# Attention and mixture of experts in one kernel: the last batch gets an order of its own

### What is the reference?

```python
x = x + attention(layernorm(x), ctx, ctx)     # 8 batches x 256 tokens x 256, 16 heads of 16
x = x + moe(layernorm(x))                     # 2048 tokens, 16 experts of 128, top 2, one shared expert

# attention: the scores are magnitudes of products of Fourier transforms
scores = abs(einsum('bhsd,bhtd->bhst', fft(Q), fft(K))) / sqrt(16)
out = softmax(scores) @ V @ Wo.T + bo

# moe
logits = flat @ router_w.T
topk_scores, topk_idx = top_k(logits + router_bias, 2)
out = sum of the two chosen experts, weighted by softmax(topk_scores)
    + (silu(flat @ sh_gate.T) * (flat @ sh_up.T)) @ sh_down.T
```

### What was edited?

The last batch leaves the common loop and each engine gets a written order for it. The probabilities of its third and fourth pairs of units go to tiles that are idle by then (`k_head`, `ctx_t`, `xn`), so no home is used twice. GpSimd keeps one subtraction of three and then only scatters, with the two layernorms at fixed places; VectorE has seven of eight, and places the first list directly behind the rank matmuls. Shared-expert units take PSUM banks 5, 4, 3 and 2 in turn, where before they shared three banks with all other late units, and two of them move ahead of the last products.

```diff
-LATE_MISC = 3
+BANKS = (6, 7, 5, 4, 3, 2)
+SHARED_BANKS = (2, 3, 4, 5)
+END_BANKS = (0, 1, 2)
...
-CHAIN = [("o3", 7), ("f_h", 6), ("g0", 0), ("f_router", 6), ("f_out0", 7), ("f_out1", 7),
-         ("g1", 0), ("g2", 0), ("f_h", 7), ("g3", 0), ("f_router", 7), ("g0", 1), ("d0", 0), ("rank", 1), ("d1", 0), ("g1", 1), ("g2", 1),
-         ("g3", 1), ("g0", 2), ("d0", 1), ("d1", 1), ("visits", 0), ("g1", 2), ("g2", 2), ("g3", 2), ("d0", 2), ("d1", 2)]
-NORMALISE_BEHIND = ("g1", 0)
+LAST_BATCH = [("fill", 0), ("o3", 6), ("fill", 1), ("rank", 0), ("fill", 2), ("f_out0", 6), ("fill", 3), ("f_out1", 6), ("o0", 7), ("o1", 7),
+              ("g0", 0), ("g2", 0), ("o2", 7), ("o3", 7)]
+CHAIN = [("g1", 0), ("f_h", 5), ("f_out0", 7), ("f_out1", 7), ("g3", 0), ("f_router", 5), ("f_h", 6), ("f_router", 6), ("f_h", 7), ("d0", 0),
+         ("f_router", 7), ("d1", 0), ("g0", 1), ("rank", 1), ("g1", 1), ("g2", 1), ("g3", 1), ("visits", 0), ("d0", 1), ("g0", 2), ("d1", 1),
+         ("g1", 2), ("g2", 2), ("g3", 2), ("d0", 2), ("d1", 2)]
+DVE_CHAIN = [("o2", 7), ("o3", 7), ("f_out0", 7), ("f_out1", 7), ("g2", 0)] + CHAIN[4:]
+ACT_CHAIN = [("g0", 0), ("g1", 0), ("f_h", 5), ("h", 6), ("f_h", 6), ("h", 7), ("f_h", 7)] + CHAIN[9:]
...
 LESS_MAX_POOL = (1, 3, 5)
+LAST_LESS_MAX_POOL = (1,)
...
+        def z_tile(b, u, kt):
+            if b < B - 1 or u < 2:
+                return z[:, u % 2, kt, :]
+            if u == 2:
+                return k_head[:, (B + kt) % QK].rearrange("p m k s -> p (m k s)")
+            return ctx_t[:, 0:2].rearrange("p a k s -> p (a k s)") if kt == 0 else xn[:, :, :, :].rearrange("p a t d -> p (a t d)")
...
+            def second(s, half, between=None):
...
                 for t in tiles:
+                    if t == tiles[-1] and between is not None:
+                        layernorm_2(between)
                     sort(t, 1, second_out)
...
+            pool.wait_ge(pos_done, 1)
+            pool.wait_ge(numbered, 1)
+            pool.wait_ge(h_ready, SEGMENT_BATCHES[0])
+            for half in range(2):
+                first(0, half)
+            layernorm_2(B - 2)
+            second(0, 0, B - 1)
+            second(0, 1)
+            pool.wait_ge(h_ready, B)
+            pool.wait_ge(pos_done, 2)
+            for half in range(2):
+                first(1, half)
+            for half in range(2):
+                second(1, half)
...
+            add_bias(B - 1)
+            for n in LAST_LESS_MAX_POOL:
+                less_max(B - 1, FIRST_ORDER[n])
+            pool_route(pool, layernorm_2)
             pool_experts(pool)
...
+            misc_reads(B - 2, PAIR_SLOTS - 1)
+            largest((B - 4) * ST, SEGMENTS[1][0])
+            choose(0)
+            less_max(B - 1, FIRST_ORDER[0])
+            misc_read_of("o3", B - 2)
+            place(0)
+            less_max(B - 1, FIRST_ORDER[2])
+            normalise_heads(B - 2)
+            less_max(B - 1, FIRST_ORDER[3])
+            misc_read_of("f_out0", B - 2)
+            less_max(B - 1, FIRST_ORDER[4])
+            misc_read_of("f_out1", B - 2)
+            less_max(B - 1, FIRST_ORDER[5])
+            misc_read_of("o0", B - 1)
+            less_max(B - 1, FIRST_ORDER[6])
+            misc_read_of("o1", B - 1)
+            less_max(B - 1, FIRST_ORDER[7])
             dve_experts(dve, route, misc_read_of, normalise_heads)
...
-                if kt == 0 and b * NU + u >= 2:
+                if kt == 0 and b * NU + u >= 2 and not (b == B - 1 and u >= 2):
                     made(act, f"o{(u - 2) % NU}", b if u >= 2 else b - 1)
...
+            for n in range(PAIR_SLOTS):
+                take_abs(B - 1, FIRST_ORDER[n])
+                if n == 1:
+                    normalise_2(B - 3)
+                if n > 0:
+                    take_exp(B - 1, FIRST_ORDER[n - 1])
+            take_exp(B - 1, FIRST_ORDER[PAIR_SLOTS - 1])
...
                 if n > 0:
                     pe.wait_ge(misc_read[m], n)
+                elif m in SHARED_BANKS:
+                    pe.wait_ge(abs_done, B * PAIR_SLOTS - (2 if BANKS[m] // 2 == 2 else 0))
...
+            for name, at in LAST_BATCH:
+                if name == "fill":
+                    last_transposed_scores(FIRST_ORDER[2 * at:2 * at + 2])
+                else:
+                    shared_use(name, at)
             pe_experts(pe, shared_use)
```

More of the change, by code:

```diff
@@ L80, in misc_at, with pool_takes @@
     uses = [(name, b + ahead) for name, ahead in PLAN[i] if 0 <= b + ahead < B and (name, b + ahead) not in PROLOGUE]
-    return uses + [("bias", 0)] * ((b, i) == (-1, 5)) + [("rank", 0)] * ((b, i) == (7, 2))
+    return uses + [("bias", 0)] * ((b, i) == (-1, 5))
 def misc_banks():
[L86 to L90, removed]
+    early = PROLOGUE + [use for b in range(-1, B - 1) for i in range(PAIR_SLOTS) for use in misc_at(b, i)]
+    behind = [use for use in LAST_BATCH + CHAIN if use[0] != "fill"]
+    shared = [use for use in behind if use[0][0] in "gd"]
+    early += [use for use in behind if use not in shared]
+    assert len(early + shared + LAST_UNITS) == len(set(early + shared + LAST_UNITS))
+    found, count = {}, [0] * len(BANKS)
+    for uses, banks in ((early, range(MISC)), (shared, SHARED_BANKS), (LAST_UNITS, END_BANKS)):
         for n, use in enumerate(uses):
-            found[use] = n % banks, count[n % banks]
-            count[n % banks] += 1
+            m = banks[n % len(banks)]
+            found[use] = m, count[m]
+            count[m] += 1
     return found
 MISC_AT = misc_banks()
+def pool_takes(b):
+    return LAST_LESS_MAX_POOL if b == B - 1 else LESS_MAX_POOL
 def less_max_number(b, i, where):
-    return sum((at in LESS_MAX_POOL) == bool(where) for at in range(i + 1)) + b * (
+    return sum((at in pool_takes(b)) == bool(where) for at in range(i + 1)) + b * (
         len(LESS_MAX_POOL) if where else PAIR_SLOTS - len(LESS_MAX_POOL))
@@ L153, in program @@
         ps_y = ps[:, 4, 0:D]
-        ps_misc = [ps[:, i, :] for i in (6, 7, 5)]
+        ps_misc = [ps[:, i, :] for i in BANKS]
         ident = sb("ident", [P, P])
@@ L291, in program @@
         s_full = sem("s_full")
-        misc_full = [sem(f"misc_full{m}") for m in range(LATE_MISC)]
-        misc_read = [sem(f"misc_read{m}") for m in range(LATE_MISC)]
+        misc_full = [sem(f"misc_full{m}") for m in range(len(BANKS))]
+        misc_read = [sem(f"misc_read{m}") for m in range(len(BANKS))]
         ln1_bn = sem("ln1_bn")
@@ L507, in sort, with first @@
                                              h_all[:, t, :], None).then_inc(done, 16)
-            def first(s, half, some=slice(None)):
-                for t in HALVES[s][half][some]:
+            def first(s, half):
+                for t in HALVES[s][half]:
                     sort(t, 0, first_out[s][half])
-            def second(s, half):
+            def second(s, half, between=None):
                 tiles = HALVES[s][half]
@@ L585, in combine @@
                                                ALU.mult, ALU.add).then_inc(out_done, 1)
-            for name, at in CHAIN:
+            for name, at in DVE_CHAIN:
                 misc_read_of(name, at)
@@ L607, in dve_experts @@
                     result(v - 2)
-                for name, at in LOOP_UNITS.get(v, ()):
-                    misc_read_of(name, at)
             for v in (VISITS - 2, VISITS - 1):
@@ L641, in hidden_t @@
                 nc.scalar.activation(hid_t[:, v % 2, :], ps_hid_t, ACT.Copy).then_inc(hid_t_done, 1)
-            normalise_2(B - 2)
-            for name, at in CHAIN:
-                if name not in DVE_USES:
+            for name, at in ACT_CHAIN:
+                if name == "h":
+                    normalise_2(at)
+                elif name not in DVE_USES:
                     evacuate(name, at)
-                if (name, at) == NORMALISE_BEHIND:
-                    normalise_2(B - 1)
             rows_to_sbuf(0)
@@ L655, in act_experts @@
                     hidden_t(v - 1)
-                for name, at in LOOP_UNITS.get(v, ()):
-                    if name not in DVE_USES:
-                        evacuate(name, at)
             hidden_t(VISITS - 1)
@@ L681, in gate_up @@
                     pe.wait_ge(hid_done, v - 1)
+                if v == 1:
+                    read(pe, *of_bank[2])
                 for c in range(KT):
@@ L692, in hidden_transpose @@
                     pe.wait_ge(hid_t_done, v)
+                else:
+                    read(pe, *of_bank[3])
                 nc.tensor.transpose(ps_hid_t, hid[:, v % 2, :], ident[:, :]).then_inc(hid_t_full, 1)
@@ L699, in down @@
                     pe.wait_ge(y_done, v)
+                else:
+                    read(pe, *of_bank[4])
                 nc.tensor.matmul(ps_y, hid_t[:, v % 2, :], w_d[:, bass.ds(e, 1), :].rearrange("p o n -> p (o n)"),
@@ L708, in pe_experts @@
             read(pe, "visits", 0)
+            of_bank = {BANKS[MISC_AT[use][0]]: use for use in CHAIN if use[0][0] in "gd"}
             rows_transpose(0)
```

(71 more changed lines are left out.)

1 line of the change is left out of this document (removed).

### What did one profiled run look like?

How to read it: one execution, slowest core, us unless ns; L and a number is a source line. 1 busy time by engine, 2 the same in 40 slices (tenths; PEclk the granted TensorE clock), 3 DMA queues, 4 the chain that set the end, 5 groups by cost and what they waited for, 6 DMA issues and landing times.

```text
span 384.1 us, 7017 instructions
## 1 busy us (share of the span) xinstructions
PE 321.9 (84%) x2241; PEld 214.0 (56%) x2241; DVE 254.6 (66%) x571; ACT 211.8 (55%) x362; POOL 200.7 (52%) x219
## 2 busy tenths in 40 slices
PE   3798978998998979979787667899879999999850
PEld 2455545554655545646444334565468888888430
DVE  1188898989979888797899744464224444444287
ACT  2427878697786985875767664410045555554300
POOL 3334738466574473563544458577516666655400
PEclk9999999999999998999898596999999999999995
DMA  7205642640644507209321201139345554542196
GB/s 218 79 15 201 220 135 107 220 162 21 206 166 159 169 33 221 111 3 321 118 79 56 89 29 73 60 117 321 115 140 156 157 158 143 157 140 82 32 368 256
DMA packets 37314, 53.87 MB, mean 140 GB/s; under 512 B 7450, under 2 KB 30109, under 8 KB 35232
## 3 DMA queue, kind: packets, MB, share of 16 engines
q1 hardware_dynamic: 33488, 44.77, 35.1%
q0 software_dynamic: 3792, 8.66, 6.5%
HBM read 40.16 MB, written 15.21 MB: 144 GB/s over the span
## 4 chain that ended last, share of the span: by engine, by line
PE 53%; DVE 20%; issue 11%; POOL 7%; ACT 5%; DMA 2%; SPq 1%; DVEq 0%; POOLq 0%; ACTq 0%
PE ps L1183 13%; PE ps L683 11%; DVE neg_max L937 7%; PE ps L1214 6%; PE ps L700 5%; PE ps L1299 5%; POOL sorted_rows L506 5%; PE ps L1326 4%; PE ps L674 3%; PE ps L1177 2%; ACT z L1085 2%; DVE o_norm L955 2%; DVE w_gu L617 2%; ACT z L1094 2%; DVE x L584 2%
## 5 line engine op out<-in xcount | busy, mean ns | idle before, releaser
L937 DVE TENSOR_REDUCE neg_max<-ps 128x4 f32<-128x1024 f32 x64 | 77.5, 1214 | 25.6 <-PE ps L1326 14.9
L1085 ACT ACTIVATE z<-ps 128x1024 f32<-128x1024 f32 x64 | 65.4, 1022 | 44.7 <-PE ps L1299 37.3
L864 POOL TENSOR_TENSOR z<-z,all_max 128x1024 f32<-128x1024 f32 x24 | 58.5, 2439 | 50.0 <-ACT z L1085 49.9
L1299 PE MATMUL ps<-q_t,k_head 32*128 32x256 f32 x448 | 66.2, 414 | 6.7 <-ACT z L1085 4.3
L1094 ACT ACTIVATE z<-z 128x1024 f32<-128x1024 f32 x64 | 67.3, 1052 | 4.5 <-POOL z L864 3.8
L557 POOL DMA_INDIRECT y_dram<-xn,ids x47 | 46.2, 984 | 39.9 <-issue 27.5
L1326 PE MATMUL ps<-k_head,q_t 32*128 32x512 f32 x224 | 66.0, 666 | 0.0
L926 DVE TENSOR_TENSOR z<-z,all_max 128x1024 f32<-128x1024 f32 x40 | 52.5, 1314 | 6.8 <-ACT z L1085 6.8
L1299 PEld LDWEIGHTS ps<-q_t,k_head 32*128 32x128 f32 x448 | 39.9, 191 | 28.5 <-issue 15.4
L1214 PE MATMUL ps<-z,v_one 128*32 128x256 f32 x512 | 38.3, 421 | 13.1 <-ACT z L1094 8.9
L683 PE MATMUL ps<-w_gu,xn_t 128*128 x188 | 48.4, 380 | 0.0
(11 more groups left out here) (126 smaller groups left out, 519.4 us busy)
## 6 DMA issues: line engine op xcount, KB each, us to landing
all_max<-max_dram SPq DMA_DIRECT2D x16, 1024.0 KB, 4.6
ctx_t<-sorted_rows SPq DMA_DIRECT2D x47, 136.0 KB, 2.3
w_gu<-y_dram SPq DMA_DIRECT2D x8, 512.0 KB, 7.2
sorted_rows<-clear_tile SPq DMA_DIRECT2D x17, 136.0 KB
x<-in_x SPq DMA_DIRECT2D x8, 256.0 KB, 5.1
ctx_t<-in_ctx_t SPq DMA_DIRECT2D x8, 256.0 KB, 5.3
w_gu<-in_gate SPq DMA_DIRECT2D x4, 512.0 KB, 6.2
w_gu<-in_up SPq DMA_DIRECT2D x4, 512.0 KB, 7.4
```

Source lines behind the costliest of these rows:

```text
L864: nc.gpsimd.tensor_tensor(z[:, u % 2, kt, :], z[:, u % 2, kt, :], all_max[:, u // 2, u % 2, :], ALU.add).then_inc(less_max_done[1], 1)
L937: nc.vector.tensor_reduce(neg_max[:, g, 8 * hp:8 * hp + 8].rearrange("p (j t) -> p j t", t=ST)[:, :, t], src.rearrange("p r (m k) -> p (r ...
L1085: nc.scalar.activation(z[:, u % 2, kt, :], ps_slot[SLOT_AT["t", b, i] % SCORE_SLOTS].rearrange("p r n -> p (r n)"), ACT.Abs).then_inc(abs_ ...
L1299: last = nc.tensor.matmul(dst[:, r, m * S:m * S + S], k_head[at, b % QK, m, g, kt * P:kt * P + P], q_t[at, b % QK, g, :], start=True, stop ...
```

### How long did it take before?

| what | value |
|---|---|
| device time, median of 3 runs | 389.24 us (385.3 to 391.87) |
| the profiled execution, its own time | 385.97 us |
| span of its trace | 384.1 us |
| busy: TensorE, VectorE, ScalarE, GpSimd | 84%, 66%, 55%, 52% |
| placing of the first list on VectorE (L410 to L422) | 218.07 to 220.99 us |
| 32 scatters (L506) | 33.0 us busy, 1031 ns each, 10.5 us idle before them, 7.6 of it issue |
| last transposed scores on TensorE (L1286) | 226.56 to 227.71 us |
| chain of waits, largest engines | TensorE 53%, VectorE 20%, issue 11%, GpSimd 7% |

### Did it help?

The edit saved 2.6% of the run time.

The changed kernel took 378.94 us (median of 4 runs, 375.37 to 381.86) against 388.65 us before, a ratio of 0.974 with a 95% interval of 0.969 to 0.980: about 2.6% faster. That ratio is of the executions in the fast state, while the medians take in all of them, one slow execution of the changed kernel (381.86 us) too. The two profiled executions took 380.44 and 385.97 us, so the traces account for 5.5 us of the 9.7.

The account below looks back on a forecast made before the run. A chain of first position list, scatters, last layernorm, second list and remaining scatters was taken to bound the kernel up to the loop, starting near 272.2 instead of 280.00; keeping 7 us, 389.2 - 7 = 382.2 us, range 377 to 388.

Parts of the forecast that it names:

- the first list: First list of scatter positions: placed at once behind its rank matmuls, in 2.9 us, ready near 217.6 instead of 220.99.
- the twenty scatters: First twenty row scatters on GpSimd: at about 1.26 us each they end near 249, with both layernorms inside.
- the second list: Last batch's list of scatter positions: about 21.5 us after the last exponential instead of 23.5, hence at 252.5.
- the last exponential: End of the last batch's exponentials: about 231 instead of 233.63, with four homes but seven subtractions and the placing on VectorE.
- the twelve scatters and the first load: Last twelve scatters, landing and first load before the expert loop: 19.7 us as before, so the loop starts near 272.2.
- the loop and the end: Expert loop and everything after it, to the kernel's end: claimed unchanged.
- the kept 7: Gain kept for the whole kernel: 7 us off 389.2, giving 382.2 us.
- the chance on a change within 2%: Whole kernel time: chance 0.51 for within 2%, against 0.42 for faster by over 2% and 0.07 for slower.
- 39 us of units left after 232: TensorE's units before the loop: about 39 us left after 232, ending near 272 instead of 278.11, allowing little more gain.
- The way to slower: Last batch: seven VectorE subtractions and TensorE clock 0.50 push exponentials to 240, loop to 288, kernel 397 us; slower 0.07.

### Why was the forecast right, and where it missed?

**The main cause.** The change let TensorE work through waits that it had stood through in the last batch, and got the row scatters, the other limit, out of the way in time, so that this counted. From one fixed point near the end of batch 6, a magnitude on ScalarE, to the end of its shared-expert units TensorE was busy 59.8 us before and 59.9 after, while its idle time fell from 13.67 to 8.82 us. From the same point to the loop's start, which is the stretch meant below, it took 75.36 us before and 69.53 after, 5.83 us less. Two parts of the change fill the idle time. With two homes for the probabilities again TensorE idled 11.90 us and the kernel took 383.19 us; with the shared-expert units back on three banks and behind the last products it idled 11.48 us and took 382.67; with both undone it idled 16.29 us and took 386.51, against 378.94 us with the whole change.

Whether the two parts cover for each other is not settled. Up to the loop the traces took 69.45, 71.71 and 74.80 us in these three runs, so the homes seem worth nothing while the banks are there. But the medians lie 4.2, 3.7 and 7.6 us above that of the whole change, which adds up, and the trace with two homes had the higher clock (0.93 against 0.88).

**The scatters had to move as well.** In the kernel before, TensorE had ended its units and the loop's first transpose stood 1.88 us for the scattered rows:

```profile
280.00 0.41 PE L674 MATMUL ps<-ident,ctx_t 128*128 128x128 f32 x2 [1.88 <-DMA ctx_t<-sorted_rows]
```

With the breaks in the scatters (GpSimd's other subtractions, and a wait for the last batch's layernorm ahead of ten of them), the late placing of the first list and two homes all back, and only the banks and early units kept, the stretch took 73.65 us: TensorE then stood 2.01 us for scattered rows. So either side alone gives little, 1.7 of the 5.8 us here and 0.6 with homes and banks undone instead. With the whole change the twenty scatters ended at 248.64 and GpSimd waited until the second list at 254.05; that slack is why putting the breaks alone back moved the loop's start by 0.33 us only.

The forecast counted the first list among the links that hold the kernel. In the chain that ended last before, it is none: ten of the twenty scatters were out at 242.47, and GpSimd then stood 2.95 us for the last batch's layernorm, with the other ten behind it.

```profile
245.42 0.19 POOL L822 TENSOR_TENSOR ln_var<-ln_mv,eps_tile 128x2 f32<-128x2 f32 x1 [2.95 <-DVE ln_mv L978]
```

By these rows an earlier list alone would have made that wait longer; no run has it alone. The forecast's "near 249" for the twenty scatters was met partly by luck. Twenty at 1.26 us from 217.6 end at 242.8, and the two layernorms had held GpSimd for 3.7 us before, so 2.5 us of the sum are unnamed. In the trace the list came 1.3 us earlier and the first ten scatters took 1.27 us of GpSimd each instead of 0.96, 3.1 us in all.

**The steps that held.** The first list was forecast for 217.6 and came at 216.29; the last exponential for 231 and ended at 231.08; the twelve scatters and the first load were to take 19.7 us and took 19.8; the loop and the end were to stay and took 104.0 against 104.1 us.

**The steps that missed.** The second list was forecast for 252.5, 21.5 us behind the last exponential; it came at 254.05, 22.97 us behind it. The term missed is the work of TensorE ahead of the rank matmuls that number this list: 28 matmuls of two down units, the router and a `g` unit took 9.41 us with the granted clock at 0.50 (1.2 GHz) from 245 to 250, while the same 28 took 6.07 us at 1.00 (2.4 GHz) in the run with two homes. There the list came 19.1 us behind the last exponential, so 21.5 lies between what the two levels gave. The forecast saw TensorE's clock only as a danger for the exponentials. It also put the 19.7 us, which count from the twenty-first scatter, directly behind the list; from the list to that scatter it was 0.79 us more (254.05 to 254.84). These two terms, 1.55 and 0.79 us, are nearly all of the 2.4 us by which the loop started later than forecast (274.64 instead of 272.2).

The Trainium skill, in "TensorE: Matmul & The Clock Gate", section "What's actually happening", names these two levels, the lower one for an idle engine, and says that the number of matmuls at the lower one at a kernel's start varies from run to run. The two traces show both levels in the middle of a kernel, with 9.41 and 6.07 us for the same work; they are of two kernels, so a variation between runs of one is not shown by them.

**The size.** Forecast: 7 us, to 382.2. The traces differ by 5.5 us and the medians by 9.7, so the kept 7 was too little by 2.7, and the chance on a change within 2% was the larger one against an outcome of 2.6%. That the time landed well within the range is in part luck, since the loop in the trace started 2.4 us later than forecast. The profiled execution before (385.97 us) was near the fastest of its runs, 385.3 to 391.87, the profiled one after (380.44) near the slowest, 375.37 to 381.86. The clock goes roughly with this spread: its mean over the execution was 0.957 in the profiled one after, 0.970 and 0.961 in the two faster ones (377.45 and 375.37 us) and 0.939 in the slowest. Where in those executions it was low is not known, since they left no traces.

**Two limits close together.** Forecast: TensorE has 39 us of units left after 232 and ends near 272, which allows little more than the list does. It was busy 39.55 us from 231 on, so the work was sized rightly, but it idled 3.3 us among it and ended at 273.81, with the loop at 274.64. The forecast gave the banks and the early units no price of their own; with these undone the units ended 2.2 us later. That the two limits lie close together is shown by one run: with the second list's rank matmuls ahead of two units the list came 3.6 us earlier in the stretch and the loop only 0.63, because the loop's first transpose then stood directly behind TensorE's last unit.

**The way to slower** that the forecast named, seven subtractions on VectorE pushing the last exponential to 240, did not come about: it ended at 231.08. And TensorE's clock in that part was 0.61 from 215 to 220 us, where it had been 0.50.

The last scatter took 2.43 us from its issue to its landing, before SyncE could load rows. By the Trainium skill's "DMA: Bandwidth & Descriptors", section "Anatomy of one DMA — SWDGE (gpsimd) path", whose fit is 2.0 us plus bytes over 436 GB/s, the 136 KB of its 128 rows give an estimate of 2.3 us; the trace agrees for this one, while the 32 scatters took 2.4 to 3.6 us from issue to landing. This part did not change with the kernel.

### What carries over to other kernels?

Where two chains end within a microsecond or two of each other, a change has to move both, and undoing one part of it may show nothing in a trace (69.45 against 69.53 us to the loop with two homes again); undo parts together too, and look at the medians, before calling one of them idle. Read the gain from the idle time of the engine that carries the most work in the stretch (13.67 to 8.82 us here), with its busy time and its clock beside it, not from the wait that one engine lost. Compare traces from a common instruction: here they reached the last batch between 204.0 and 209.1 us, each with the same 1,452 matmuls on TensorE ahead of that point. In the latest one these took 179.2 us of TensorE, in that of the changed kernel 174.2, at mean clocks of 0.96 and 0.98.

### What was not expected of the hardware?

TensorE's granted clock fell between 243 and 244 us and stayed at 0.50 to 250 us, inside and behind a stretch of 5 us in which it had been busy 3.87, with router matmuls and waits of at most 0.8 us among the work. The price was 3.3 us on one piece of the path (9.41 against 6.07 us in a run where the clock stayed at 1.00), as much as a whole part of the change, the four homes, had saved in idle time (3.1 us). It was not this trace's alone: the clock was at 0.50 near this place, for 3 to 7 us, in five of the six other traces of the rewritten last batch, all but that with two homes alone. The kernel before had its fall earlier, at 0.50 from 233 to 239 us, behind 3.54 us in which TensorE stood for an exponential.
